# GpSimd's indirect DMAs of a chain of attention groups: one behind each quad of heads instead of four at a time

## The diff under test

In `slot` on POOL the loop now goes over the two quads of the slot. Ahead of each quad's DMAs stands a wait for that quad's four exponentials on ACT (`exp_done`), as long as attention runs (slots 0 to 127). Behind the wait come, by kind:

- gathers: one, in r = 2 to 5 (for the first group of a round two, at r = 7 and r = 0);
- scatters: one, at r = 6, 7 and at r = 0, 1 of the next group (for the last group of a round two, at r = 6 and 7);
- layer 3's gathers: groups 0 and 1 one a slot in slots 105 to 120, groups 2 and 3 one a quad of each in slots 121 to 128 (`GATHERS`); the ones at 135, 139 and 143 stay.

`ADDS` and `OUTS` move with them (DVE's sums from slots 107 to 109 and 124 to 127 to 110 to 130; SP's store of two groups from 119 to 124). Layer 3's rounds use the lists 1, 2, 0, 1, 2 where they used 1, 2, 1, 0, 2, so the waits ahead of their first scatter differ. The instructions on PE and ACT and their order are the same; on DVE only the sums of layer 3's results are elsewhere, on SP the one store.

```diff
-LIST_OF = [0, 1, 2, 0, 1, 2, 1, 0, 2]
+LIST_OF = [0, 1, 2, 0, 1, 2, 0, 1, 2]
...
-GATHERS = {105: [(0, 0)], 106: [(0, 1)], 107: [(1, 0)], 108: [(1, 1)], 122: [(2, 0)], 123: [(2, 1)],
...
+GATHERS = {S: [(1, *divmod(S - 105, 2 * T))] for S in range(105, 105 + 4 * T)}
+GATHERS |= {S: [(i, 2 + (2 * (S - 121) + i) // (2 * T), (2 * (S - 121) + i) % (2 * T)) for i in range(2)]
+            for S in range(121, 121 + 2 * T)}
...
-OUTS = {119: [0, 1]}
+OUTS = {124: [0, 1]}
...
                     u = round_of(K, g)
-                    if K == 3 and g == ROUNDS[u][1] and LIST_OF[u] in LIST_OF[4:u]:
-                        earlier_round = max(v for v in range(4, u) if LIST_OF[v] == LIST_OF[u])
-                        pool.wait_ge(added, 2 * last_group(earlier_round) + 2)
+                    if u == 6:
+                        for s in range(2):
+                            pool.wait_ge(gathered[s].sem, gathered[s].at(3, GROUPS - 1, 16 * T))
+                    if u > 6 and g == ROUNDS[u][1]:
+                        pool.wait_ge(added, 2 * last_group(u - 3) + 2)
...
-                if coming and not first_of_round(*coming) and r in (3, 4):
-                    gather(*coming, r - 3)
-                if r == 7 and coming and first_of_round(*coming):
-                    gather(*coming, 0)
-                if r == 0 and before_coming and first_of_round(*before_coming):
-                    gather(*before_coming, 1)
+                behind_two = around(S - PAIRS)[1]
...
-                if r == 6 and behind:
-                    scatter(*behind, range(T))
-                if r == 7 and behind:
-                    scatter(*behind, range(T, 2 * T))
-                for g, s in GATHERS.get(S, []):
-                    gather_last(g, s)
+                last_of_round = lambda K, g: g == last_group(round_of(K, g))
+                for i in range(2):
+                    if now:
+                        pool.wait_ge(exp_done.sem, exp_done.at(*now, 2 * r + i + 1))
+                    if coming and not first_of_round(*coming) and 2 <= r <= 5:
+                        s, t = divmod(2 * (r - 2) + i, T)
+                        gather(*coming, s, [t])
+                    if r == 7 and coming and first_of_round(*coming):
+                        gather(*coming, 0, [2 * i, 2 * i + 1])
+                    if r == 0 and before_coming and first_of_round(*before_coming):
+                        gather(*before_coming, 1, [2 * i, 2 * i + 1])
+                    if r >= 6 and behind and last_of_round(*behind):
+                        k = 4 * (r - 6) + 2 * i
+                        scatter(*behind, [k, k + 1])
+                    if r >= 6 and behind and not last_of_round(*behind):
+                        scatter(*behind, [2 * (r - 6) + i])
+                    if r <= 1 and behind_two and not last_of_round(*behind_two):
+                        scatter(*behind_two, [4 + 2 * r + i])
+                    for j, g, s, some in GATHERS.get(S, []):
+                        if i == j:
+                            gather_last(g, s, some)
```

More of the change, by code:

```diff
@@ L120 @@
 YRING = 3
-GATHERS = {105: [(0, 0)], 106: [(0, 1)], 107: [(1, 0)], 108: [(1, 1)], 122: [(2, 0)], 123: [(2, 1)],
[L122 to L125, removed]
-OUTS = {119: [0, 1]}
+GATHERS = {S: [(1, *divmod(S - 105, 2 * T))] for S in range(105, 105 + 4 * T)}
+GATHERS |= {S: [(i, 2 + (2 * (S - 121) + i) // (2 * T), (2 * (S - 121) + i) % (2 * T)) for i in range(2)]
+            for S in range(121, 121 + 2 * T)}
+GATHERS = {S: [(i, g, k // T, [k % T]) for i, g, k in some] for S, some in GATHERS.items()}
+GATHERS |= {S: [(1, g, s, range(T)) for g in groups for s in range(2)] for S, groups in ((135, [4, 5]), (139, [6]), (143, [7]))}
+ADDS = {110: [(0, 0)], 114: [(0, 1)], 118: [(1, 0)], 122: [(1, 1)], 124: [(2, 0)], 126: [(2, 1)], 128: [(3, 0)],
+        130: [(3, 1)], 141: [(4, 0), (4, 1), (5, 0), (5, 1)], 142: [(6, 0), (6, 1)]}
+OUTS = {124: [0, 1]}
 class Signal:
@@ L1837, in scatter, with gather @@
                         .then_inc(scattered.sem, 16)
-            def gather(K, g, s):
-                if s == 0:
+            def gather(K, g, s, some=range(T)):
+                if s == 0 and 0 in some:
                     pool.wait_ge(combined.sem, combined.at(K, g, 0))
@@ L1845, in gather @@
                 pool.sem_inc(alone, 1)
-                for t in range(T):
+                for t in some:
                     pool.indirect_dma_start(
@@ L1850, in gather, with gather_last @@
                         .then_inc(gathered[s].sem, 16)
-            def gather_last(g, s):
-                if s == 0:
+            def gather_last(g, s, some):
+                if s == 0 and 0 in some:
                     if last_count(g) > 16 * T:
```

## What the kernel has to compute

```python
for L in range(4):
    x = x + xattn[L](layernorm(x), context)
    x = x + ffn[L](layernorm(x))
```

```python
top_w, top_i = top_k(scores(h), 2)
out[row] = sum(top_w[k] * expert[top_i[k]](h[row]) for k in (0, 1))
```

## The kernel as it stood

| what | value |
|---|---|
| median of 3 runs | 2311.7 us (2299.11 to 2314.4) |
| profiled execution, its own time | 2327.16 us |
| its span in the profile | 2324.9 us |
| busy share of the span, PE / PEld / DVE / ACT / POOL | 81 / 59 / 54 / 45 / 38% |
| stretch of layers 0 and 1 | to about 870 us |
| slots 0 to 127 | 928 to about 2178 us |

### Its profile

How to read it: one execution, slowest core, us unless ns; L and a number is a source line. 1 busy time by engine, 2 the same in 40 slices (tenths; PEclk the granted TensorE clock), 3 DMA queues, 4 the chain that set the end, 5 groups by cost and what they waited for, 6 DMA issues and landing times.

```text
span 2324.9 us, 35906 instructions
## 1 busy us (share of the span) xinstructions
PE 1882.5 (81%) x11063; PEld 1361.8 (59%) x11063; DVE 1257.7 (54%) x3435; ACT 1053.7 (45%) x3422; POOL 890.2 (38%) x891
## 2 busy tenths in 40 slices
PE   3999999999999877787788899777899686586744
PEld 2565655655556876555565778565787454454543
DVE  2456566576565322455556667565667555464522
ACT  1443444434444222766555445465444465465411
POOL 1565776676766212132332111431210423423242
PEclk9999999999999898988888999798999787687767
DMA  4505106205100975331004463103564432324355
GB/s 136 194 4 185 71 11 210 98 10 124 65 7 22 295 232 178 122 97 56 18 23 144 151 247 111 32 21 131 166 223 133 125 93 62 107 82 135 104 153 151
DMA packets 165578, 263.27 MB, mean 113 GB/s; under 512 B 23900, under 2 KB 98718, under 8 KB 165022
## 3 DMA queue, kind: packets, MB, share of 16 engines
q1 hardware_dynamic: 143166, 231.26, 31.1%
q0 software_dynamic: 12288, 25.19, 3.8%
q10 hardware_dynamic: 9936, 4.53, 0.7%
HBM read 196.48 MB, written 82.46 MB: 120 GB/s over the span
## 4 chain that ended last, share of the span: by engine, by line
PE 48%; DVE 16%; ACT 11%; issue 9%; another core or an unknown queue 9%; SPq 3%; DMA 2%; POOL 2%; DVEq 0%; POOLq 0%; ACTq 0%
PE up L940 10%; PE Y L1025 6%; PE up L1007 6%; PE Y L949 5%; ACT prob L1194 4%; PE A L825 3%; PE B L833 2%; PE D L843 2%; PE up L1012 2%; ACT probT L1200 2%; DMA wg<-list 2%; DVE w_tile L1361 1%; DVE nmax L1392 1%; ACT kbd L1182 1%
## 5 line engine op out<-in xcount | busy, mean ns | idle before, releaser
L1902 POOL TENSOR_TENSOR hid<-tg,uc 112x512 f32<-112x512 f32 x192 | 250.0, 1304 | 169.5 <-ACT uc L1249 151.7
L1834 POOL DMA_INDIRECT list<-xn,pos x192 | 191.9, 999 | 304.2 <-DVE pos L1534 256.1
L1200 ACT ACTIVATE probT<-B 128x512 f32<-128x512 f32 x256 | 157.2, 614 | 304.4 <-PE B L833 234.6
L949 PEld LDWEIGHTS Y<-wd,hid 112*128 112x128 f32 x1536 | 203.6, 195 | 145.1 <-issue 138.8
L1615 DVE SCALAR_TENSOR_TENSOR tg<-tg,up 112x512 f32<-112x512 f32 x192 | 131.1, 683 | 217.3 <-ACT tg L1245 217.3
L949 PE MATMUL Y<-wd,hid 112*128 112x128 f32 x1536 | 208.5, 279 | 36.7 <-DVE ytmp L1625 36.7
L1726 DVE COPY xsT<-Y 128x128 f32<-128x128 f32 x255 | 73.4, 288 | 288.4 <-PE Y L977 205.2
L1245 ACT ACTIVATE tg<-up 112x512 f32<-112x512 f32 x192 | 114.5, 596 | 238.2 <-PE up L940 234.0
L833 PE MATMUL B<-const,prob 128*128 128x128 f32 x1024 | 184.3, 309 | 47.1 <-ACT probT L1200 30.2
L833 PEld LDWEIGHTS B<-const,prob 128*128 128x128 f32 x1024 | 132.4, 159 | 147.1 <-issue 138.9
L1194 ACT ACTIVATE prob<-up,nmax 128x128 f32<-128x128 f32 x596 | 212.4, 390 | 3.4 <-DVE nmax L1392 2.6
(11 more groups left out here) (238 smaller groups left out, 4055.8 us busy)
## 6 DMA issues: line engine op xcount, KB each, us to landing
w_tile<-wt SPq DMA_DIRECT2D x43, 768.0 KB
list<-w_tile SPq DMA_DIRECT2D x21, 1536.0 KB, 13.2
w_tile<-wt SPq DMA_DIRECT2D x45, 512.0 KB
w_tile<-wt SPq DMA_DIRECT2D x55, 321.0 KB
wg<-list SPq DMA_DIRECT2D x255, 64.0 KB
wd<-wt SPq DMA_DIRECT2D x18, 768.0 KB
list<-wu SPq DMA_DIRECT2D x186, 64.0 KB
wd<-wt SPq DMA_DIRECT2D x16, 512.0 KB
```

What stands on the lines that cost most here:

```text
L949: mm = pe.matmul(Y4[:, t, :], hid[0:rows, i % HRING, t * P:(t + 1) * P], wd[0:rows, i, :], start=(c == 0 and t == 0), stop=(c == PER_UNIT[ ...
L1200: act.activation(probT[:, (2 * r + i) % 4, :, :], B4[:, :, :], ACT.Copy).then_inc(probT_done.sem, 1)
L1834: pool.indirect_dma_start(out=list_to(K, g)[:, :], in_=xn2[:, t, :], in_offset=None, out_offset=bass.IndirectOffsetOnAxis(ap=pos[:, g, s, ...
L1902: pool.tensor_tensor(hid[0:rows, i % HRING, :], tg[0:rows, i % 2, :], uc[0:rows, i % 2, :], ALU.mult).then_inc(hid_ready.sem, 1)
```

## Forecast, written ahead of the run

Rows of indirect DMAs on POOL were taken to hold up PE's signals. Savings of 40 + 36 + 9 + 18 = 103 us from the profiled 2327.2 gave 2224, times 0.9934 = 2209 us; range 2125 to 2285 us.

## On the chip

Faster: a run takes 4.0% less time than it did.

The changed kernel takes 2223.4 us in the median of 4 runs (2212.4 to 2227.2), the kernel before 2313.1 us in the runs beside it: a ratio of 0.960, 95% interval 0.957 to 0.964. On another chip, later, it was 0.959 (0.953 to 0.964). Forecast were 2209 us, a ratio of 0.956. The profiled execution took 2212.4 us with a span of 2210.4.

A forecast was written before the change was run, and what follows sets the result against it.

The forecast's parts named there:

- the 104 us read from the chain: Chain in 928:2184: 183 us unexplained by any engine, less 79 us in two pieces on SP's queue, read as lost time.
- A: Gathers in the middle of a round, ten rows of eight in slots 0 to 104: about 4 us a row, 40 us saved.
- B: Scatters in the middle of a round, nine rows of eight, some four still following each other: 36 us saved.
- the pair of 6.3 and 2.4 us: Prices of DMA rows: eight in a row cost 6.3 us, the four still together 2.4, saving about 4 a row.
- C: Six scatter rows of a round's last group, two a quad: 1.5 us each, between 0 and 4, 9 us saved.
- Four, then pairs: Scatters of a round's last group: how the eight would issue, saving 1.5 us a row.
- D: Slots 105 to 107, 24 DMAs in one row, 26.5 us lost: 18 us back, between 10 and 26.
- E: Slots 120 to 125, up to 23.5 us lost: 0 taken as gain, between -10 and 15.
- the slower rival: POOL sets the end in slots 121 to 128, 40 DMAs taking 50 us, and deviations come late: 2338 us, chance 0.07.
- The first gathers of a round: Three places where the first gather waits for the stores, so a row remains: 0, between -1 and 2 us each.
- The added waits: POOL's waits ahead of its DMAs: nothing lost, as POOL had been idle 22.9 us before the scatter.
- The signs named in advance: ACT's remote waits under 25 us, r = 3 slots near 7, slots 105 to 107 near 25, clock there above 0.9.

The follow-up runs named there:

- paused: Kernel before, old order, with 24 bare semaphore increments on POOL behind each gather and scatter of groups in the middle of a round; 0.970 of before.
- no_waits: Changed kernel without the waits for the exponentials, same order on POOL; 0.992 of the kernel before.
- gathers_alone: Kernel before with only the gathers of groups in the middle of a round changed, one behind each quad's exponentials in r = 2 to 5; 0.973 of before.
- scatters_alone: Kernel before with only the scatters changed to the changed kernel's, with their waits; 0.983 of before.
- fours: Kernel before with its rows of eight in the middle of a round cut into two rows of four, each in its own slot; 0.975 of before.
- later: Changed kernel with the DMAs one step later and fewer at a round's first gathers; 2207.1 us, 0.947 of the kernel before.
- paced: Kernel before, old order, with a fill of 128x1536 numbers on POOL behind each indirect DMA of the chain; 1.007 of before.
- plain: Kernel before with gathers in the middle of a round as plain DMAs from POOL's queue, reading fixed rows of the list; 0.979 of before.

## Looking back

### Why the prediction was right

**The reading of the profile.** That the lost time lay in late signals of PE beside rows of indirect DMAs, and that single ones make nothing wait, held: paused and no_waits show it from both sides. That the 104 us read from the chain stand beside 108 and 103 us in the slots is luck. They were 183 us less two long pieces on SP's queue, taken for no loss. In the changed kernel both pieces are gone, the longest left is 7.1 us (10.0 in its second profile), and of the rest 47 us still stand, so by the chain 57 of the 104 came back and not all. The two pieces go with the scatters: in gathers_alone they stand, with 39.4 and 34.2 us, in scatters_alone none is over 9.0. The forecast rests on the windows, not on this.

**A and B** came out as forecast, 39 and 36 us for 40 and 36, but both prices behind them were too high by about 2 us, and the saving of 4 us a row was right because their difference was. The term that was mis-sized is the pair of 6.3 and 2.4 us. Eight in a row cost 4.0 us in the mean with gathers (paused, -40 for ten rows) and 4.7 with scatters (paused, -33 for the seven that it spaces); four cost 0.6 to 0.8 (fours), and taking apart those that were left gave 2 us at most (later). The windows I had priced them from lie in groups that gave 4.2 to 6.9 us, and in none of those that gave nothing. Single groups of gathers gave between 0 and 7.5 us: in slots 27 to 29, 35 to 37 and 67 to 69 the rows cost nothing or 0.6 us. In the first two of these one event of PE is recorded late, by 0.8 us; in the third PE's signals are late by 4.6 us, and still little is lost. For slots 35 and 36 the chain of before and that of the changed kernel consist of the same pieces (15.2% and 15.2% PE scores, 13.9 and 14.0% exponentials). Why some rows make signals late and others hardly, the traces do not show.

**C** failed: 9 us forecast, none measured. "Four, then pairs" was the mistake. `pos` comes at the end of r = 6, so four are due at once, and the quads of r = 7 are over when POOL comes to the other four. The timeline of POOL shows the eight scatters of such a group as one row still, of which these are the first and the last:

```profile
1211.53 1.01 POOL L1839 DMA_INDIRECT list<-xn,pos  x1 [11.39 <-DVE pos L1537]
...
1220.51 1.00 POOL L1839 DMA_INDIRECT list<-xn,pos  x1 [0.30 <-issue]
```

**D and E** gave 25 and 14 us for 18 and 0. For E I had misread the table: it puts 16 gathers of layer 3 into slots 121 to 128, one a quad in turn for groups 2 and 3, and not 32 (the words "one a quad of each" on the change are wrong in this). So no long row was left there, the clock in slots 120 to 125 rose from 0.78 to 0.90, and the slower rival's 50 us of POOL were 24 x 1.25 = 30 and could not decide.

**The first gathers of a round**, forecast to gain nothing, gained nothing: the scatters that moved there lengthen the row. In slots 24 and 25 of the changed kernel:

```profile
1081.31 0.96 POOL L1852 DMA_INDIRECT ytmp<-list,pos  x1 [0.30 <-issue]
...
1082.15 0.60 ACT L1203 ACTIVATE probT<-B 128x512 f32<-128x512 f32 x1 [7.12 <-remote]
...
1085.14 0.98 POOL L1839 DMA_INDIRECT list<-xn,pos  x1 [0.30 <-issue]
```

ACT waits 7.12 us there, and the two slots together take 24.6 us for 20.7 before. Slots 22 and 23, which four of the scatters left, take 10.9 for 17.5, so the place as a whole loses nothing: 35.6 us for 38.1 in slots 22 to 25, and 35.4 in later.

**The added waits** cost nothing that the traces show, as forecast. What a late POOL costs is seen in paced, 14 and 31 us at a time.

**The conversion**: the profile of before lay 0.6% above its median in the result's runs, that of the changed kernel 0.5% below its own, so the spans differ by 114.5 us and the medians by 90; the forecast of 103 lies between. So the 14 us by which 2209 was short of 2223 belong to which executions were profiled, and to no term of the sum.

**The signs named in advance** came in part. Slots 105 to 107 take 24.0 us for "near 25", and the r = 3 slots shown 5.4 and 9.4 for "near 7". ACT's remote waits fell to 26.9 us, not under 25; the clock is 0.64 and 0.86 in two of these places, not above 0.9; and rows of four and the last groups' rows of eight stayed.

**The rule of the Trainium skill** by which nothing should have changed, of the page "SBUF — State Buffer", section "SBUF: two separate sides", did not decide: rows of indirect DMAs do cost the engines time, 0.960 against 1. The waits are for PE's signals, of which that rule does not speak. Plain DMAs of the same bytes on the same queue made nothing wait (plain).

### What to carry to other kernels

Where GpSimd issues several indirect DMAs one behind the other, look whether the waits beside them end without a visible releaser. If they do, put other instructions between them. Here 2 us and more from start to start freed PE's signals; eight in a row cost 4 to 8 us where PE was waited for, four in a row 0.6 to 0.8 us in the mean and up to some 2.5 in single places. The same gathers as plain DMAs in rows of eight cost nothing that shows. To pace them, a wait for a signal of the work beside them is better than filling time on GpSimd with SBUF writes, which slowed VectorE threefold.

### What was not expected of the hardware

Plain DMAs from GpSimd, eight in 4.4 us, left PE's signals alone, and indirect ones by the same queue, eight in 9.8 us, did not: ACT's copy began up to 6.25 us behind the end of PE's transposes, and at most 0.04 us beside plain or spaced ones. DVE's normalizations of 128x128 took 1123 ns in the mean beside POOL's fills of 128x1536 and 353 ns beside its indirect DMAs.
